# Two-layer dense graph attention: the running maximum in PSUM, the chunk's maximum handled in front of the turn, a lead of three tiles

### What is the reference?

```python
q, k, v = (x @ w + b for w, b in ...)          # 3125 nodes, 2 heads of 64
alpha = sum(q[dst] * k[src]) / sqrt(64)        # for each of 100,000 edges and each head
amax = segment_max(alpha, dst)
ex = exp(alpha - amax[dst])
denom = segment_sum(ex, dst)
a = ex / (denom[dst] + 1e-16)
out = segment_sum(a * v[src], dst).mean(heads) + x @ ws + bs
```

### What was edited?

The running maximum (`RP`) moves from SBUF to PSUM banks 6 and 7; only the last tile's result goes to SBUF. The transposes of a chunk's maximum (`move_max`), its reduction and its spreading move from the start of the next chunk's scores to the end of its own: the transposes stand before the last weighted tile of the chunk in front, the spreading behind it. The normalization moves to the start of a chunk and has one instruction less, as the small constant is added in ScalarE's copy of the sums. The lead falls from four tiles to three.

```diff
@@ -31,11 +31,12 @@
 QUINTS = NT // QN
 SLOTS = 28
 CBUFS = 3
-LEAD = 4
+LEAD = 3
 BANKS = 6
 EMPTY = 2.0 ** -60
 GAP_SCALE = 4.09
 GAP_BIAS = -97.2
+assert SLOTS == NT + LEAD
 assert ND >= N and D <= 512 and MW <= P
 FILLS = 50
 EARLY_FILLS = 8
@@ -101,7 +102,7 @@
         CL = sb("counts_and_logs", CBUFS * QN * D)
         WL = sb("layer_weights", 128 + 128 + 128 + 64)
         BR = sb("bias_rows", 2 * 128 + 64)
-        BC = sb("bias_columns", 18)
+        BC = sb("bias_columns", 19)
         ident = sb("identity", 128)
         identh = sb("identity16", 128, f16)
         small = sb("small", 224)
@@ -192,6 +193,7 @@
 
         Ts = T[0:P, :].rearrange("p (s h d) -> p s h d", s=SLOTS, h=HEADS)
         RM, MB = (t[0:P, :].rearrange("p (h d) -> p h d", h=HEADS) for t in (Rt, MBt))
+        RP = PS[0:P, 6:8, 0:D]
         C5 = [CL[0:P, r * QN * D:(r + 1) * QN * D].rearrange("p (t d) -> p t d", t=QN) for r in range(CBUFS)]
         qT, kT = qTt[:, :], kTt[:, :]
         V = Vt[0:P, :].rearrange("p (t h c) -> p t h c", t=NT, h=HEADS)
@@ -558,7 +560,7 @@
                     act.wait_ge(sem("scores_in_psum"), QN * (k - 1))
                 nc.scalar.activation(G5[k % 2], C5[k % CBUFS], ACT.Exp, scale=-GAP_SCALE, bias=BC[0:P, 17:18]).then_inc(sem("gaps_ready"), 1)
 
-            act.wait_ge(sem("gap_bias_set"), 1)
+            act.wait_ge(sem("gap_bias_set"), 2)
             for l in range(2):
 
                 act.wait_ge(sem("bias_scaled"), 1)
@@ -581,15 +583,13 @@
 
                 def copy_sums(c):
                     act.wait_ge(sem("weighted_sums"), l * ATT + (c + 1) * NT)
-                    nc.scalar.activation(DN, DEN, ACT.Copy).then_inc(sem("sums_out"), 1)
+                    nc.scalar.activation(DN, DEN, ACT.Identity, bias=BC[:, 18:19]).then_inc(sem("sums_out"), 1)
 
                 def next_h(c):
                     act.wait_ge(sem("projected"), l * CH + c + 1)
                     nc.scalar.activation(h_(1, c * D, D), PS[F:128, 4, 0:D], ACT.Identity, bias=BC[F:128, 16:17]).then_inc(sem("attended"), 1)
 
                 for c in range(CH + 1):
-                    if c:
-                        spread(c - 1)
                     for i in range(NT):
                         if c:
                             exps(c - 1, i)
@@ -600,6 +600,8 @@
                             logs(k)
                     if c:
                         copy_sums(c - 1)
+                    if c < CH:
+                        spread(c)
                 if l == 0:
                     next_h(CH - 1)
             ln_act(1, O, osq, ovar)
@@ -623,6 +625,7 @@
                 dve.wait_ge(sem("vector_chain"), chain[0])
 
             nc.vector.memset(BC[:, 17:18], GAP_BIAS).then_inc(sem("gap_bias_set"), 1)
+            nc.vector.memset(BC[:, 18:19], 0.5e-16).then_inc(sem("gap_bias_set"), 1)
             nc.vector.memset(halfc[:, :], 0.5).then_inc(sem("half_set"), 1)
             nc.vector.memset(X[:, HALF - 1, 1, :], 0.0).then_inc(sem("pad_zeroed"), 1)
             dve.wait_ge(sem("ident_ready"), 1)
@@ -857,7 +860,10 @@
                     dve.wait_ge(sem("scored"), n + 1)
                     if i > 1:
                         dve.wait_ge(sem("max_run"), done)
-                    nc.vector.tensor_tensor(RM, RM if i > 1 else Ts[:, (n - 1) % SLOTS], Ts[:, n % SLOTS], ALU.max).then_inc(sem("max_run"), 1)
+                    if i == 1:
+                        dve.wait_ge(sem("max_spread"), l * CH + c)
+                    nc.vector.tensor_tensor(RM if i == NT - 1 else RP, RP if i > 1 else Ts[:, (n - 1) % SLOTS], Ts[:, n % SLOTS], ALU.max
+                                            ).then_inc(sem("max_run"), 1)
 
                 def column_max(c):
 
@@ -876,8 +882,7 @@
                 def normalize(c):
 
                     dve.wait_ge(sem("sums_spread"), l * CH + c + 1)
-                    link(nc.vector.tensor_scalar(rec, DEN, 1e-16, None, ALU.add))
-                    link(nc.vector.reciprocal(rec, rec))
+                    link(nc.vector.reciprocal(rec, DEN))
                     nc.vector.tensor_tensor(AOn, AO, rec, ALU.mult).then_inc(sem("normalized"), 1)
 
                 def outputs(c):
@@ -886,19 +891,18 @@
                                             BR[0:MW, 256:320].unsqueeze(1).to_broadcast([MW, BLK, F]), ALU.add).then_inc(sem("attended"), 1)
 
                 for c in range(CH + 1):
+                    if c >= 2:
+                        normalize(c - 2)
                     for i in range(NT):
-                        if c >= 2 and i == LEAD - 1 and l:
+                        if c >= 2 and i == LEAD and l:
                             outputs(c - 2)
                         if c < CH:
                             score(c, i)
-                        if c and i == 1:
-                            column_max(c - 1)
-                        if c >= 2 and i == 2:
-                            normalize(c - 2)
                         if c < CH and i >= 2:
                             running(c, i - 1)
                         if c < CH and i == NT - 1:
                             running(c, i)
+                            column_max(c)
                         if c and by_vector(c - 1, i):
                             shift(c - 1, i)
                 normalize(CH - 1)
@@ -1121,10 +1125,6 @@
                     for i in range(LEAD):
                         if c < CH:
                             scores(c, i)
-                        if c and i == 1:
-                            move_max(c - 1)
-                        if c and i == 3:
-                            spread_max(c - 1)
                     if c >= 2:
                         project(c - 2)
                     for i in range(NT):
@@ -1132,6 +1132,10 @@
                             weighted(c - 1, i)
                         if c < CH and i + LEAD < NT:
                             scores(c, i + LEAD)
+                        if c < CH and i == NT - 2:
+                            move_max(c)
+                    if c < CH:
+                        spread_max(c)
                     if c:
                         spread_sums(c - 1)
                 project(CH - 1)
```

### Where does the old version spend its time?

The page is one execution under the profiler, slowest core; times in us unless marked ns, Lnnn a source line. Parts: engine busy times, 40 slices in busy tenths (PEclk is TensorE's granted clock), DMA queues, the critical chain, the costliest instruction groups (busy, mean ns, idle before and its releaser), DMA issues.

```text
span 4188.1 us, 58128 instructions
## 1 busy us (share of the span) xinstructions
PE 3247.0 (78%) x19359; PEld 1766.0 (42%) x19359; DVE 2801.9 (67%) x8586; ACT 846.1 (20%) x931; POOL 2875.9 (69%) x1903
## 2 busy tenths in 40 slices
PE   5877777777777787887777777677777787777776
PEld 3555555555555555555555555322222232222222
DVE  5666666666666666666666665676677657777666
ACT  2000000000000000000000001544444434444442
POOL 3588888888888888888888887266666625666652
PEclk7989899899888888998989988899999979999998
DMA  8411111111111111111111111322222203222210
GB/s 318 110 13 13 13 13 13 13 13 13 13 13 13 13 13 13 13 13 13 13 13 13 13 13 6 64 65 54 54 54 55 60 5 81 59 54 54 54 43 8
DMA packets 221373, 155.27 MB, mean 37 GB/s; under 512 B 145285, under 2 KB 202091, under 8 KB 221291
## 3 DMA queue, kind: packets, MB, share of 16 engines
q0 software_dynamic: 137984, 26.19, 11.0%
q1 hardware_dynamic: 63145, 120.71, 10.1%
q10 hardware_dynamic: 20162, 7.27, 0.9%
HBM read 112.79 MB, written 41.22 MB: 37 GB/s over the span
## 4 chain that ended last, share of the span: by engine, by line
POOL 29%; issue 26%; PE 16%; DVE 13%; DMA 12%; ACT 3%; POOLq 0%; ACTq 0%; DVEq 0%; SPq 0%
POOL edge_counts L388 14%; POOL nodes_and_gaps L379 14%; DMA edge_counts<-small 11%; DVE running_max L860 5%; PE PS L1068 5%; DVE scores L850 4%; PE PS L1065 3%; PE PS L1091 3%; PE PS L982 2%; DVE scores L874 1%; POOL scores L422 1%; PE PS L1098 1%; PE PS L1046 1%; DVE dense_weights L880 1%; ACT nodes_and_gaps L559 1%
## 5 line engine op out<-in xcount | busy, mean ns | idle before, releaser
L982 PE MATMUL PS<-scores 128*128 128x320 bf16 x11760 | 1846.4, 322 | 532.2 <-DVE scores L724 525.7
L982 PEld LDWEIGHTS PS<-scores 128*128 128x128 bf16 x11760 | 1224.5, 105 | 1166.0 <-DVE scores L724 541.2
L388 POOL DMA_INDIRECT edge_counts<-small x752 | 1211.8, 1611 | 263.8 <-issue 229.2
L422 POOL TENSOR_TENSOR scores<-scores,max_of_targets 125x896 f32<-125x896 f32 x320 | 808.9, 2565 | 667.3 <-ACT max_of_targets L575 667.3
L379 POOL DMA_INDIRECT nodes_and_gaps<-xj_rows,small x784 | 798.2, 1018 | 290.2 <-issue 183.2
L685 DVE SCALAR_TENSOR_TENSOR scores<-PS,small,scores 128x256 bf16<-128x256 f32 x784 | 332.7, 480 | 673.2 <-PE PS L962 538.6
L724 DVE TENSOR_SCALAR scores<-scores,small 128x192 bf16<-128x192 bf16 x3920 | 745.8, 297 | 3.6 <-issue 0.2
L850 DVE TENSOR_TENSOR scores<-PS,counts_and_logs 125x896 f32<-125x896 f32 x350 | 379.7, 1085 | 374.6 <-issue 260.0
L860 DVE TENSOR_TENSOR running_max<-running_max,scores 125x896 f32<-125x896 f32 x322 | 524.7, 1629 | 1.5
L1065 PE MATMUL PS<-nodes_and_gaps,identity_scaled 125*125 125x448 bf16 x700 | 212.1, 385 | 239.3 <-DVE scores L850 237.9
L1091 PE MATMUL PS<-scores,v_nodes 125*64 125x448 f32 x1400 | 351.2, 586 | 23.1 <-ACT scores L580 14.0
(11 more groups left out here) (163 smaller groups left out, 1913.1 us busy)
## 6 DMA issues: line engine op xcount, KB each, us to landing
counts_and_logs<-edge_counts SPq DMA_DIRECT2D x70, 980.0 KB
edge_counts<-counts_and_logs SPq DMA_DIRECT2D x50, 766.0 KB
nodes_and_gaps<-xj_rows,small POOLq DMA_INDIRECT x784
edge_counts<-small POOLq DMA_INDIRECT x752
counts_and_logs<-edge_counts SPq DMA_DIRECT2D x70, 113.8 KB
scores<-in_edge_attr_dram ACTq DMA_DIRECT2D x95, 48.0 KB
scores<-in_edge_attr_dram ACTq DMA_DIRECT2D x95, 16.0 KB
out_dram<-nodes_and_gaps SPq DMA_DIRECT2D x1, 756.0 KB
```

Of the source, the lines that this page charges most:

```text
L388: pool.indirect_dma_start(cnt_dram, bass.IndirectOffsetOnAxis(ap=index[:, s:s + 1], axis=0), value[:, s:s + 1], None, compute_op=ALU.add). ...
L422: nc.gpsimd.tensor_tensor(t, t, MB, ALU.subtract).then_inc(sem("shifted"), 1)
L982: ins = nc.tensor.matmul(PS[:, b, 0:HI * F], onehot[:, s, b * P:b * P + 128], spread[:, s, i].rearrange("p h f -> p (h f)"), start=first a ...
```

### How long did it take before?

| | |
|---|---|
| median of 3 runs | 4189.13 us (4188.83 to 4194.15) |
| the profiled execution's own time | 4189.97 us |
| its span in the trace | 4188.1 us |
| mean granted TensorE clock | 0.907 |
| TensorE busy, share of the span | 3247.0 us, 78% |
| VectorE | 2801.9 us, 67% |
| GpSimd | 2875.9 us, 69% |
| ScalarE | 846.1 us, 20% |
| score adds, VectorE, L850 | 350, mean 1085 ns |
| running maxima, VectorE, L860 | 322 records with both inputs named, mean 1629 ns |
| subtractions, GpSimd, L422 | 320, mean 2565 ns |
| exponentials of a tile, ScalarE, L580 | 350, mean 937 ns |
| gap logarithm and exponential for five tiles, ScalarE, L555 and L559 | 70 of each, mean 2067 and 2162 ns |
| first and last running maximum | start at 2693.0 and 4108.4 us |

### Faster or slower?

Faster: a run takes 4.6% less time than it did.

The changed kernel takes 3996.16 us (median of 4 runs, 3993.53 to 3999.28) against 4189.12 us: the ratio is 0.9535, 95% interval 0.9522 to 0.9547, 193 us less. Its profiled execution has a span of 3997.5 us.

The account below looks back on a forecast made before the run. It took VectorE and TensorE as partly in series before, TensorE as pacing after: 64 us for tiles, 2 for gap exponentials, about 18.5 for the turn, chunks 85 to 86, 17 less, twelve giving 200; 3990 us, range 3940 to 4070.

Parts of the forecast that it names:

- What bounds a chunk before: In attention-layer chunks, VectorE and TensorE run partly in series because slots free behind the next tile's scores; two tiles take 7.83 us.
- The maximum's duration: VectorE's running maximum, with one operand and the output in PSUM, takes about 1.1 us in every case.
- first reason: With the running maximum in PSUM at about 1.1 us, VectorE needs 4.4 us for two tiles.
- way to the other side: Maximum still collides with GpSimd at 2 us, nothing opens, shorter lead exposes ScalarE's work: 4250 us; chance of slower 0.03.
- TensorE's pace at a lead of three: Mid chunk the series loop opens and TensorE sets the pace: 5.8 us for two tiles, 64 us for 22.
- gap exponentials: ScalarE's gap exponentials, hidden less well by a shorter lead, add 2 us to a chunk.
- The turn: Between chunks, last score add, maxima, transposes, sums, reciprocal, scores and projection stay in series: about 18.5 us.
- The sum: A chunk of the attention layers falls from 102.65 to 85 to 86 us, 17 us less; twelve give 200 us.

### Why was the prediction right, and where its reasons were not?

The time was forecast as 3990 us (3940 to 4070) and is 3996 us. The main cause of the gain is the lead of three tiles, which brings 154 of the 193 us. With it, a tile's slot in SBUF is freed by weighted sums that stand on TensorE ahead of the next tile's scores, where with four they stood behind. Changed alone, the lead takes the kernel from 4190 to 4036 us. When one slot is taken from the changed kernel (27 instead of 28, lead still three), which puts the freeing sums behind the next scores again, it takes 4217 us, and two tiles take 6.98 us instead of 5.64.

- **What bounds a chunk before.** Forecast: VectorE and TensorE run partly in series, through the freeing of slots. Shown: two tiles took 7.83 us before; in the changed kernel with its lead put back to four, each maximum takes 1.09 us and two tiles still take 6.98 us, with VectorE idle for 2.88 of them.
- **The maximum's duration.** Forecast 1.1 us in every case, against 2 beside GpSimd. Measured 1.09 us, but for the first maximum of each chunk, which still reads two SBUF tiles (1.09 to 2.78 us); GpSimd's subtraction fell from a median of 2.93 to 2.09 us. The Trainium skill, "SBUF — State Buffer", section "Who interferes with whom", says that a VectorE instruction with two SBUF inputs contends with a GpSimd instruction that reads SBUF, and one with at most one SBUF input, outside the two-port modes, does not; these durations agree.
- **What that duration is worth: the step that failed.** The prediction's first reason was that with the maximum in PSUM VectorE then needs 4.4 us for two tiles, and its way to the other side was that a maximum that keeps its 2 us would let nothing open and give 4250 us. In the changed kernel with the maximum put back in SBUF it did keep its 1.97 to 1.99 us, and the kernel took 3997 us, the same as with PSUM. At a lead of three VectorE then needs 2.9 us a tile, and TensorE needs as much with its waits (5.81 us for two), so the time that PSUM saves on VectorE becomes idle time there. I repeated the error before that run: I expected 4070 us from 2.3 + 1.98 us for two maxima, durations read at the other lead. Only at a lead of four is the maximum in PSUM worth something: as the only change to the kernel before it gave 4119 us, 71 less.
- **TensorE's pace at a lead of three.** Forecast 5.8 us for two tiles plus 2 us a chunk for gap exponentials; measured 5.64, and 5.81 with the gap exponentials in mid chunk (29.05 us for ten tiles). The path is right; the pair was put 0.16 us too long, some 2 us in a chunk.
- **The turn.** This is the stretch from a chunk's last scores to the first weighted tile, in which the chunk's maximum, the normalization and the projection follow each other. Forecast 18.5 us (its own terms add up to 18.05), measured 21.1 us in a turn of layer 1. A gap exponential holds back the last weighted tiles (2.26 us idle), which the sum had put in the middle of the chunk, and the projection's two steps took 1.75 us each with the clock falling to half, against 0.97 and 0.96 us at full clock with the PSUM maximum as the only change. The new order of the turn is worth 39 us: with a lead of three and the maximum in SBUF, the old order took 4036 us and the new 3997; by the traces some 27 us of it fall in layer 1 and 9 in layer 2. The forecast had no term for the order; it had only compared whole chunks. The order holds three things, the chunk's maximum handled earlier, the normalization placed earlier and one instruction less in it, and no run separates them.
- **The sum.** 17 us for twelve chunks was forecast. Measured: 16.7 us in layer 1 (102.65 to 86.0) and 13.7 us in layer 2 (102.65 to 89.0), which makes 182 of the 193 us; the rest is in the first and last chunks, as the spans of the two profiled executions differ by 190.6 us and their last reciprocals show 99.9 us of that in layer 1 and 90.7 in layer 2. Why the chunks of layer 2 are 3 us longer than those of layer 1 was not tried. That the chunk came out at the forecast 85 to 86 us in layer 1 is partly luck: the middle was put some 2 us too long and the turn 2.6 us too short, and the terms as written (64, 2 and 18.5 us) add up to 84.5.

So the total was right because all parts were changed together. Taken in this sequence, the lead brings 154 us, the order 39 and the PSUM maximum 1, which is less than the spread of the runs. An engineer who took the forecast's first reason and moved only the maximum would have gained 71 us, none of which comes on top of what the lead gives without it. The shares are others in another sequence: beside the PSUM maximum the new order brought 5 us at a lead of four (within the spread of the runs), and 44 at three.

### What carries over to other kernels?

When a ring of buffers is refilled behind a consumer on an in-order engine, look at where the instruction that frees the slot stands in that engine's queue: a longer lead with the same number of slots can put it behind the next producer and make two engines run in series. Here 28 slots, 25 tiles of a chunk and a lead of three fit, and one tile more of lead or one slot less took two tiles from 5.64 to 6.98 us. So match the slots to tiles plus lead before making any instruction cheaper. A collision that doubles an instruction costs time only as far as it makes its engine slower than the slowest one; work that out from durations at the new pace, as those of colliding instructions change with it.

### What was not expected of the hardware?

The collision of VectorE's maximum with GpSimd's subtraction settled into a cadence, and into another one at the other pace. In the kernel before, at a lead of four, the maximum in SBUF took 2.31 and 1.98 us in turns (start us, us, engine, line):

```profile
3078.88 2.31 DVE L860 TENSOR_TENSOR running_max<-running_max,scores 125x896 f32<-125x896 f32 x1
...
3082.12 1.98 DVE L860 TENSOR_TENSOR running_max<-running_max,scores 125x896 f32<-125x896 f32 x1
```

In the changed kernel with the maximum put back in SBUF, at a lead of three, it took 1.93 to 1.99 us each time between 2866 and 2890 us, and GpSimd, whose subtraction takes 2.07 us alone, ran one in 2.91 us (29.10 us for ten), in step with VectorE's tile of 2.9 us.

The granted clock of TensorE fell to its lower level in the turn between two chunks. Each row gives a stretch and its length, the busy time of PE, PEld, DVE, ACT and POOL with the number of instructions, then the clock (1.00 is 2.4 GHz, 0.50 is 1.2 GHz) and the DMA's share and GB/s, in the changed kernel:

```profile
2912.00:2915.00 3.00, 1.30 (x6) 0.29 (x4) 2.97 (x3) 0.95 (x1) 3.00 (x3) 1.00 0.00 0
2915.00:2919.00 4.00, 3.80 (x9) 1.06 (x10) 3.05 (x4) 0.00 (x0) 4.00 (x3) 0.68 0.00 0
2919.00:2923.00 4.00, 3.19 (x7) 0.50 (x6) 0.91 (x1) 2.61 (x4) 4.00 (x2) 0.50 0.00 0
2923.00:2926.00 3.00, 3.00 (x8) 0.91 (x10) 0.00 (x0) 1.76 (x1) 3.00 (x3) 0.50 0.00 0
2926.00:2930.00 4.00, 4.00 (x22) 0.84 (x18) 1.94 (x2) 0.49 (x1) 4.00 (x3) 0.92 0.00 0
```

TensorE had worked 1.30 of 3 us, waiting for the reciprocal, before its clock fell from 2.4 to 1.2 GHz; after 3.00 of 3 us of work it was back at 0.92 in the mean of 2926 to 2930. The first four weighted matmuls took 1.76 us at the lower level against 0.97 us at full clock. The Trainium skill, "TensorE: Matmul & The Clock Gate", section "What's actually happening", describes two states of 1.2 and 2.4 GHz set by how busy the engine has been; the rows agree on both levels.
